# The seam between attention and experts: a low part ahead of stores, weights converted earlier, row blocks loaded apart

## The chip, the core and the metric

One core of a Trainium2 chip runs one program. The time is device microseconds of one execution; the kernel before took 829.93 us (median of 3 runs, 829.52 to 830.57).

## The reference, cut to what matters

An image patch embedding (32 images, 16 tokens each) is joined with 128 text tokens of 192 numbers per image; then come one causal attention layer with 12 heads and one mixture-of-experts layer, each after a layer norm and with a residual. What the change touches lies where the two layers meet:

```python
h = h + attention(layernorm(h))                  # softmax(Q K^T / 8, causal) V, 12 heads, W_O
x = layernorm(h)
probs = softmax(x @ Wr)                          # 8 experts, the 2 best of each token
topk_p, topk_i = top_k(probs, 2);  topk_p /= topk_p.sum(-1)
pos = place of the token in its expert's queue   # cumulative count over all tokens
keep = pos < 864                                 # capacity: 4608 tokens / 8 * 1.5
hidden = gelu(x @ w1[e] + b1[e]);  y = hidden @ w2[e] + b2[e]
h = h + sum over the token's experts of topk_p * keep * y
```

## The kernel before, in words

Tokens go through attention in 18 pairs of 128-row tiles: 2 pairs of image tokens and 16 of text tokens. Every engine has a list of small steps, written out by hand; `step_pe`, `step_dve`, `step_act`, `step_pool` and `step_sp` issue it, and an argument of a step (`residual(0)`, `low_r(1)`) says how many pairs back it works. The last steps (`s == TAIL`) have a list of their own, which finishes the last three pairs. Numbers are carried as two 16-bit parts: ScalarE (ACT) makes the high part with a copy, GpSimd (POOL) or VectorE (DVE) the low part as what is left, and TensorE (PE) multiplies both.

At the end of a pair, `merge` (PE) and `residual` (DVE) give `h1`; `norm_h` (DVE) normalizes it into `xn`, `high_r` (ACT) and `low_r` (POOL, L1647) split that into `rows`, PE transposes `rows`, `evac_r` (ACT, L1508, `x2t`) copies the result, and `router` (PE) and a chain of small DVE steps choose the experts. `send_to` (DVE, L1250) writes the addresses `sli`; it waits until the stores of the pair before have landed (semaphore `dsp`). `send` (POOL, L1655) then stores the pair's rows by these addresses into `xg_d` in DRAM, four stores a pair, and `send_img` (L1395) does it for image tokens.

When all stores have landed, SP loads an expert's 864 rows (7 blocks of 128, the last of 96) into `xg` (L1801, L1802). PE transposes two blocks at a time (`rows_t`, L1817, into `sps`), DVE copies them into `xgt` (`rows_e`, L1876), and `m_pe` multiplies: 12 groups of five matmuls of 432 columns (L1829), six for each half of the rows, with a GELU of each group on ACT (L1861) and the split of its result on ACT (L1866) and DVE (L1915), then the second layer (L1847). PE may run ahead of ACT's GELU by three groups. For later experts the rows are prepared in groups 7 to 10 of the expert before.

The weights of an expert arrive in `stage` as 32-bit numbers. `w1_hi`, `w2_hi` (ACT, L599, L615) and `w1_lo`, `w2_lo` (DVE, L603, L621) convert them; `b2r` (L2000, L2014) holds the second bias of all experts.

Of the kernel before, what the change touches and what calls it, by code (L numbers as in the profile page):

```python
# [29 lines left out]
F16 = mybir.dt.float16  # L30
# [7 lines left out]
P = 128  # L38
# [37 lines left out]
def build(nc, x, txt, gam, bet, wemb, bemb, wq, wk, wv, wo, wr, w1, b1, w2, b2, out):  # L76
# [4 lines left out]
    with ExitStack() as ctx:  # L81
# [500 lines left out]
            rid ond ash asl atp ata atv wod h1d st2 l2r l2n l2h l2l x2p x2e rtd dld erd mhd cud cpd sld sldi dspi dsp outd vil vst  # L582
            kcp kic lgd init chain pchain""".split()
        S = {n: sem(n) for n in names}
        names = "mchain w1d w2d b2d xld sel gtp gte w1hd w1ld w2hd w2ld f1d gld hhd hld f2d b2h b2l y2d add".split()
        S.update({n: sem("m_" + n) for n in names})


# [323 lines left out]
        def step_dve(v, ch, s, par):  # L912
# [322 lines left out]
            def address(off):  # L1235
# [4 lines left out]
                ch.done(v.scalar_tensor_tensor(sl[:, :, :], ix[:, :, :], float(CAP), pk2[:, :, :], ALU.mult, ALU.add), "sl")  # L1240
                ch.done(v.tensor_scalar(ov[:, :, :], pk2[:, :, :], float(CAP), 65536.0, ALU.is_ge, ALU.mult), "sl")

            def send_to(off):
                p = s - off
                if not live(p) or not isb(p):
                    return
                ch.after(v, "sl")
                ch.after(v, "row")
                wait(v, "dsp", 64 * (p - 2))
                v.tensor_tensor(sli[:, :, :], sl[:, :, :], ov[:, :, :], ALU.add).then_inc(S["sld"], 1)  # L1250
# [112 lines left out]
            else:  # L1363
# [15 lines left out]
                norm(0, 1); evac(0, 5); pick(2); start_at(1); norm_h(1); slot(2); address(2); evac(0, 6)  # L1379
                inv(0, 2); send_to(2); norm(0, 2); evac_a(0, 0); evac(0, 7); inv(0, 3); norm(0, 3); logits(1)  # L1380
                top(1); top_at(1); shift(1); chosen(1); one_hot(1); total(1); inv_total(1); shares(1)
                both(1); inv_both(1); fill(1); next_ids(1); evac_a(0, 1); residual(0); stats2(0); counted(1)
                aggr2(0); pick(1); var_h(0); slot(1); start_at(0); address(1); send_to(1); norm_h(0)
                logits(0); top(0); top_at(0); shift(0); chosen(0); one_hot(0); total(0); inv_total(0)
                shares(0); counted(0); both(0); pick(0); inv_both(0); slot(0); fill(0); address(0)
# [12 lines left out]
        def step_act(a, s, par):  # L1398
# [104 lines left out]
            def evac_r(off):  # L1503
                p = s - off
                if not live(p):
# [2 lines left out]
                a.activation(x2t[:, :, :].rearrange("p b (j c) -> p j b c", j=2),  # L1508
                             poh[:, 0:6 * P].rearrange("p (j b c) -> p j b c", j=2, b=3), ACT.Copy).then_inc(S["x2e"], 1)

            def exp_r(off):
                p = s - off
                if not live(p):
                    return
                wait(a, "dld", p + 1)
                a.activation(exr[:, :, :], dl[:, :, :], ACT.Exp).then_inc(S["erd"], 1)
# [51 lines left out]
            else:  # L1568
# [7 lines left out]
                cast(0, 3); cast_i(0, 3); evac_a(1, 1); high(0, 8); exp_r(2); high(0, 9); high_a(0, 0); exps(0, 4)  # L1576
                exps(0, 5); cast(0, 4); cast_i(0, 4); exps(0, 6); cast(0, 5); cast_i(0, 5); cast(0, 6); cast_i(0, 6)
                exps(0, 7); high_a(0, 1); cast(0, 7); cast_i(0, 7); evac_a(0, 0); high_r(1); high_a(0, 2); evac_r(1)
                high_a(0, 3); exp_r(1); evac_a(0, 1); high_r(0); evac_r(0); exp_r(0)

        def init_pool(g, c):

# [10 lines left out]
        def step_pool(g, s, par):  # L1593
# [72 lines left out]
            if s < TAIL:  # L1666
                low_i(2, 6)
                low_p(2, 7)
                low_i(2, 7)
                low_r(3)  # L1670
                send(4, 0, 0)
                low_p(1, 0)
                low_i(1, 0)
                low_p(1, 1)
                low_i(1, 1)
                low_a(2, 2)
                send(4, 0, 1)
                low_a(2, 3)
                low_p(1, 2)
                low_i(1, 2)  # L1680
                low_p(1, 3)
                low_i(1, 3)
                send_img(6, 0)
                inv_x(-1)
                send(4, 1, 0)
                low_x(-1)
                low_p(1, 4)
                low_i(1, 4)
                low_p(1, 5)
                low_i(1, 5)  # L1690
                low_a(1, 0)
                send(4, 1, 1)
                send_img(6, 1)
                inv_h(2)
                low_a(1, 1)
                low_p(1, 6)
            else:
                low_i(2, 6); low_i(2, 7); low_p(2, 7); low_r(3); low_p(1, 0); low_i(1, 0); low_p(1, 1); low_i(1, 1)
                low_a(2, 2); low_i(1, 2); low_p(1, 2); low_p(1, 3); low_i(1, 3); low_a(2, 3); send(4, 0, 0); send(4, 0, 1)
                low_p(1, 4); low_p(1, 5); low_i(1, 4); low_i(1, 5); send(4, 1, 0); send(4, 1, 1); low_a(1, 0); low_p(1, 6)  # L1700
                low_i(1, 6); low_p(1, 7); low_i(1, 7); low_a(1, 1); inv_h(2); low_r(2); low_p(0, 0); low_i(0, 0)
                low_i(0, 1); low_p(0, 1); low_a(1, 2); send(3, 0, 0); low_p(0, 2); low_a(1, 3); low_p(0, 3); low_i(0, 2)
                low_i(0, 3); send(3, 0, 1); send(3, 1, 0); low_i(0, 4); low_p(0, 4); send(3, 1, 1); low_a(0, 0); low_p(0, 5)
                low_i(0, 5); low_p(0, 6); inv_h(1); low_i(0, 6); low_a(0, 1); low_p(0, 7); low_i(0, 7); low_r(1)
                send(2, 0, 0); low_a(0, 2); send(2, 0, 1); low_a(0, 3); send_img(4, 0); send(2, 1, 0); send(2, 1, 1); send_img(4, 1)
                inv_h(0); send(1, 0, 0); send(1, 0, 1); low_r(0); send(1, 1, 0); send(1, 1, 1); send(0, 0, 0); send(0, 0, 1)
                send(0, 1, 0); send(0, 1, 1); send_img(0, 0); send_img(0, 1)

        def h_of(p):
# [81 lines left out]
        def m_sp(sp, t, par, prep, one, two):  # L1791
            if prep:
                n, place = t + 1, 1 - par
                if one and n > 1:
                    wait(sp, "w1hd", 3 * (n - 1))
                    wait(sp, "w1ld", 2 * (n - 1))
                    load_w1(sp, n, place)
                wait(sp, "xld", 32 * n)
                wait(sp, "gtp", NX * (n - 1))
                wait(sp, "sel", 4 * (n - 1))  # L1800
                sp.dma_start(xg[:, place, 0:FB, :], xg_d[bass.ds(n * CAP, FB * P), :].rearrange("(b p) n -> p b n", p=P)).then_inc(S["xld"], 16)  # L1801
                sp.dma_start(xg[0:CAP - FB * P, place, FB, :], xg_d[bass.ds(n * CAP + FB * P, CAP - FB * P), :]).then_inc(S["xld"], 16)  # L1802
                if one:
                    wait(sp, "w2hd", 2 * (n - 1))
                    wait(sp, "w2ld", 2 * (n - 1))
                    load_w2(sp, n, place)

        def m_pe(pe, t, par, prep, one, two):
            def rows_t(q):

                if q == 0:
                    wait(pe, "xld", 32 * (t + 2))
                wait(pe, "gte", NX * (t + 1) + q - 1)
                for b in range(2 * q, min(2 * q + 2, NB)):
                    for c in range(3):
                        o = xtb[q % 2][:, ((b % 2) * 3 + c) * P:((b % 2) * 3 + c) * P + BLK[b]]
                        mm = pe.transpose(o, xg[0:BLK[b], 1 - par, b, c * DH:(c + 1) * DH].bitcast(F16), ident[0:BLK[b], 0:BLK[b]])  # L1817
                mm.then_inc(S["gtp"], 1)

            if one:  # L1820
                wait(pe, "w1hd", 3 * (t + 1))
                wait(pe, "w1ld", 2 * (t + 1))
                wait(pe, "gte", NX * (t + 1))
            for q in range(NQ):
                if one:
                    hf, m = divmod(q, 6)
                    wait(pe, "gld", NQ * t + q - 2)
                    for n, (w, b, e) in enumerate(TERMS):
                        mm = pe.matmul(f1b[q % 3][:, 0:HALF], (w1h, w1l)[w][:, par, b, m * P:(m + 1) * P],  # L1829
# [2 lines left out]
                if q in F2AT and (one, two)[F2AT[q][0]]:  # L1832
# [15 lines left out]
                                           start=False, stop=n == 17)  # L1848
                            n += 1
                    mm.then_inc(S["f2d"], 1)  # L1850
                if prep and PREP0 <= q < PREP0 + NX:
                    rows_t(q - PREP0)

        def m_act(a, t, par, prep, one, two):
            for q in range(NQ):
# [14 lines left out]
                    w1_hi(a, t + 1, 1 - par, q - 4)  # L1870

        def m_dve(v, ch, t, par, prep, one, two):
            def rows_e(q):
                wait(v, "gtp", NX * (t + 1) + q + 1)
                for b in range(2 * q, min(2 * q + 2, NB)):
                    i = v.tensor_copy(xgt[:, 1 - par, :, b * P:b * P + BLK[b]],  # L1876
                                      xtb[q % 2][:, (b % 2) * 3 * P:((b % 2) * 3 + 3) * P].rearrange("p (c n) -> p c n", c=3)[:, :, 0:BLK[b]])
                i.then_inc(S["gte"], 1)

            def choose():  # L1880

                wait(v, "xld", 32 * (t + 1))
                wait(v, "add", 16 * NB * (t - 1))
                x_ = xg[:, par]
# [20 lines left out]
                                ALU.mult).then_inc(S["y2d"], 1)  # L1905

            if prep and not one:
                for q in range(NX):
                    rows_e(q)
            for q in range(NQ):  # L1910
                if one:
                    hf, m = divmod(q, 6)
# [11 lines left out]
                if q - 1 in F2AT and (one, two)[F2AT[q - 1][0]]:  # L1924
                    second(*F2AT[q - 1])
                if prep and one and PREP0 <= q < PREP0 + NX:
                    rows_e(q - PREP0)
        def m_pool(g, t, par, prep, one, two):
            if two:
                tt = t - 1  # L1930
# [41 lines left out]
        with nc.Block() as block:  # L1972
# [19 lines left out]
            @block.scalar  # L1992
            def _(a):
                run(lambda s, par: step_act(a, s, par))
                for b in range(3):
                    w1_hi(a, 0, 0, b)
                for z in range(2):
                    w2_hi(a, 0, 0, z)
                wait(a, "b2d", 16)
                a.activation(b2r[:, :, :], b2s, ACT.Copy).then_inc(S["b2h"], 1)  # L2000
                for b in range(3):
                    w1_hi(a, 1, 1, b)
                steps(a, lambda *b: m_act(a, *b))

            @block.vector
            def _(v):
                ch = Chain("chain")
                run(lambda s, par: step_dve(v, ch, s, par))
                for b in range(2):
                    w1_lo(v, 0, 0, b)  # L2010
                for z in range(2):
                    w2_lo(v, 0, 0, z)
                wait(v, "b2h", 1)
                v.tensor_tensor(b2r[64:P, :, :], b2s[64:P, :, :], b2r[64:P, :, :], ALU.subtract).then_inc(S["b2l"], 1)  # L2014
                for b in range(2):
# [30 lines left out]
```

## Time and profile before

| | us |
|---|---|
| median of 3 runs | 829.93 |
| profiled execution | 829.61 |
| its span | 827.5 |
| PE busy | 730.3 (88%) |
| DVE busy | 646.9 (78%) |
| ACT busy | 591.1 (71%) |
| POOL busy | 511.0 (62%) |

Attention ends and the experts begin near 600 us of the span. In 40 slices of 20.7 us, PE's busy tenths are 9 nearly everywhere but 8, 5, 0, 7 in slices 29 to 32, and the granted clock of TensorE, in tenths, is 8, 5, 7 in slices 30 to 32. The clock has two levels: 1.00 granted is 2.4 GHz, 0.50 is 1.2 GHz.

### The profile page before, as it was taken

Reading aid. Unit: us, or ns where it says so; the run is one execution under the profiler, and the core shown is the slowest. Engines: PE = TensorE matmul, PEld = TensorE weight load, DVE = VectorE, ACT = ScalarE, POOL = GpSimd, SP = SyncE. Lnnn points to the kernel's source line nnn. Section 1 sums busy time; section 2 is a strip of 40 time slices with the busy share of each in tenths; the row PEclk is TensorE's granted clock in tenths of the full one; section 3 lists DMA queues with packets and bytes.
Section 4 is the critical chain, followed back from the end, with each engine's and each line's share of the span. In section 5 each row is a group of like instructions: output and inputs, shape, how many; then the busy total and the mean of one; then the engine's idle time right before and its main releaser. Section 6 shows DMA issues by size and latency. Waiting matters only on the chain.

```text
span 827.5 us, 25417 instructions
## 1 busy us (share of the span) xinstructions
PE 730.3 (88%) x9539; PEld 606.4 (73%) x9539; DVE 646.9 (78%) x1848; ACT 591.1 (71%) x1383; POOL 511.0 (62%) x612
## 2 busy tenths in 40 slices
PE   3599489999999999999999999988507999999995
PEld 3599357888788888888888888876404777777774
DVE  6884378899999999999999999999653666666651
ACT  1866268888788888788888888876245767777761
POOL 7846425566577877677776777766660444445455
PEclk9799799999999999999999999999857999999998
DMA  8944113111012212121211214410005666665333
GB/s 281 232 131 90 47 59 105 36 38 39 14 45 51 57 27 53 49 54 39 57 49 48 49 43 101 122 41 16 26 3 162 136 144 147 144 146 94 34 31 35
DMA packets 97035, 63.60 MB, mean 77 GB/s; under 512 B 48047, under 2 KB 91548, under 8 KB 96657
## 3 DMA queue, kind: packets, MB, share of 16 engines
q1 hardware_dynamic: 85648, 51.24, 24.1%
q0 software_dynamic: 11264, 10.74, 8.2%
q8 instruction: 76, 1.25, 0.7%
q14 instruction: 47, 0.38, 0.2%
HBM read 39.60 MB, written 24.15 MB: 77 GB/s over the span
## 4 chain that ended last, share of the span: by engine, by line
PE 59%; DVE 13%; ACT 8%; issue 6%; POOL 2%; DMA 1%; POOLq 0%; ACTq 0%; DVEq 0%; SPq 0%
PE pj L686 9%; PE po L803 7%; PE pj L692 6%; PE pj L1829 5%; PE po L1847 4%; PE sps L725 4%; PE ptp L1847 4%; PE ops L1829 3%; DVE xn L1059 3%; PE po L792 2%; PE ptp L744 2%; PE ops L767 2%; PE ptp L745 2%; DVE nm L922 2%; PE sps L732 2%
## 5 line engine op out<-in xcount | busy, mean ns | idle before, releaser
L1936 POOL DMA_INDIRECT out<-y,tok x56 | 90.7, 1620 | 112.7 <-DVE y L1904 80.6
L1606 POOL TENSOR_TENSOR pl<-p,ph 128x384 f16<-128x384 f32 x144 | 131.8, 918 | 39.1 <-ACT ph L1448 37.3
L1430 ACT ACTIVATE p<-sps,nm 128x144 f32<-128x144 f32 (+1 forms) x432 | 129.3, 390 | 18.6 <-DVE nm L922 17.4
L1915 DVE TENSOR_TENSOR h<-g,h 128x432 f16<-128x432 f32 x96 | 58.4, 608 | 69.4 <-ACT h L1866 69.0
L686 PE MATMUL pj<-xt,wqkvh 128*128 128x256 f16 x648 | 107.3, 275 | 3.6 <-ACT xt L1484 1.6
L1655 POOL DMA_INDIRECT xg_d<-rows,sli x64 | 66.3, 1035 | 44.8 <-DVE sli L1250 34.6
L932 DVE COPY pt<-ptp 128x896 f16<-128x896 f16 (+1 forms) x144 | 85.8, 606 | 2.8 <-PE ptp L748 1.4
L960 DVE SCALAR_TENSOR_TENSOR qk<-pj,qk 128x512 f16<-128x512 f32 x108 | 73.4, 680 | 15.9 <-ACT qk L1413 15.1
L922 DVE TENSOR_REDUCE nm<-sps 128x3 f32<-128x432 f32 (+1 forms) x144 | 81.8, 589 | 2.4 <-PE sps L732 2.3
L686 PE MATMUL pj<-xt,wqkvl 128*128 128x256 f16 x432 | 83.1, 274 | 0.0
L1448 ACT ACTIVATE ph<-p 128x384 f16<-128x384 f32 x144 | 74.4, 537 | 11.1 <-PE ptp L748 9.3
L1615 POOL TENSOR_TENSOR a<-a 128x384 f16<-128x384 f32 x72 | 65.7, 913 | 18.5 <-ACT a L1458 17.6
L1413 ACT ACTIVATE qk<-pj 128x512 f16<-128x512 f32 x108 | 66.8, 619 | 13.5 <-PE pj L686 13.5
L686 PEld LDWEIGHTS pj<-xt,wqkvh 128*128 128x128 f16 x648 | 58.5, 98 | 16.7 <-ACT xt L1484 7.0
L803 PE MATMUL po<-woh,at 128*128 128x192 f16 x432 | 61.7, 252 | 5.4 <-DVE at L1015 5.4
L1861 ACT ACTIVATE g<-pj,b1t 128x432 f32<-128x432 f32 x64 | 39.3, 614 | 35.5 <-PE pj L1829 34.6
L744 PE MATMUL ptp<-ident,ph 128*128 128x128 f16 x432 | 62.8, 219 | 0.2
L745 PE MATMUL ptp<-ident,pl 128*128 128x128 f16 x432 | 62.7, 219 | 0.0
L1866 ACT ACTIVATE h<-g 128x432 f16<-128x432 f32 x96 | 54.0, 563 | 3.4
L803 PE MATMUL po<-wol,at 128*128 128x192 f16 x216 | 54.4, 252 | 0.0
L773 PE MATMUL ops<-v,pt 128*128 128x65 f16 x432 | 54.0, 192 | 0.1
L774 PE MATMUL ops<-v,pt 128*128 128x65 f16 x432 | 54.0, 193 | 0.0
(251 smaller groups left out, 2394.0 us busy)
## 6 DMA issues: line engine op xcount, KB each, us to landing
stage<-in_L_ffn_w SPq DMA_DIRECT2D x16, 384.0 KB, 6.5
xg_d<-zbuf SPq DMA_DIRECT2D x8, 588.0 KB, 6.2
xg<-xg_d SPq DMA_DIRECT2D x8, 588.0 KB, 4.3
stage<-in_L_ffn_w SPq DMA_DIRECT2D x8, 576.0 KB, 6.1
out<-h SPq DMA_DIRECT2D x36, 96.0 KB
vi<-vimg_d SPq DMA_DIRECT2D x192, 16.2 KB
hin<-in_txt SPq DMA_DIRECT2D x16, 192.0 KB, 2.9
hres<-in_txt SPq DMA_DIRECT2D x16, 192.0 KB, 3.0
```

Of the source, the lines that this page charges most:

```text
L686: mm = pe.matmul(bank[:, t * 256:(t + 1) * 256], (wqkvh, wqkvl)[w][:, b, c:c + P], xt[:, q, e, :], start=i == 0, stop=i == 4)
L744: pe.transpose(bank[:, r * P:(r + 1) * P], ph[:, u % 2, r, :], ident[:, :])
L745: mm = pe.transpose(bank[:, (3 + r) * P:(4 + r) * P], pl[:, u % 2, r, :], ident[:, :])
L803: mm = pe.matmul(po[:, j * D:(j + 1) * D], at[:, j, z, c, :], w[:, c, :], start=n == 0, stop=n == 17)
L922: v.tensor_reduce(nm[:, u % 2, :], sps[u % 2][:, 0:3 * SEQ].rearrange("p (r c) -> p r c", r=3)[:, :, lo:SEQ], X, ALU.max, negate=True).the ...
L932: v.tensor_copy(pt[:, u % 2, 0:n, :], ptp[u % 2][:, 0:n * P].rearrange("p (n c) -> p n c", n=n)).then_inc(S["ptv"], 1)
L960: v.scalar_tensor_tensor(qk[:, q, 1, n, :, :, IT:SEQ], bank[:, :].rearrange("p (t j c) -> p t j c", t=2, j=2), 1.0 / WS, qk[:, q, 0, n, :, ...
L1413: a.activation(qk[:, q, 0, n, :, :, IT:SEQ], bank[:, :].rearrange("p (t j c) -> p t j c", t=2, j=2), ACT.Copy, scale=1.0 / WS).then_inc(S[ ...
L1430: i = a.activation(p32[:, u % 2, r, lo:SEQ], sps[u % 2][:, r * SEQ + lo:(r + 1) * SEQ], ACT.Exp, bias=nm[:, u % 2, r:r + 1])
L1448: a.activation(ph[:, u % 2, :, :], p32[:, u % 2, :, IT:SEQ], ACT.Copy).then_inc(S["phd"], 1)
L1606: g.tensor_tensor(pl[:, u % 2, :, :], p32[:, u % 2, :, IT:SEQ], ph[:, u % 2, :, :], ALU.subtract).then_inc(S["pll"], 1)
L1936: g.indirect_dma_start(out, bass.IndirectOffsetOnAxis(ap=tok[0:n, 1 - par, u, :], axis=0), y2[0:n, 1 - par, u, :], None, compute_op=ALU.ad ...
```

## The change

Three edits, all at the seam.

1. On POOL `low_r(0)` stands ahead of the first two of the four stores of the pair before, and no longer behind them.
2. The conversion of expert 0's weights (and the high part of `b2r`) moves from behind the attention steps into them: on ACT (`first_hi`) behind `evac_a(0, 1)`, on DVE (`first_lo`) ahead of `residual(0)`. The high part of expert 1's `w1` moves between `high_r(0)` and `evac_r(0)`. DVE then waits for all stores to `xg_d` before it makes the low part of `b2r` and of expert 1's `w1`.
3. An expert's rows are loaded in three DMAs, not two: blocks 0 and 1 (semaphore `xla`), blocks 2 to 5 and block 6 (`xld`). PE's first matmuls of expert 0 wait for the copies of blocks 0 to 3 alone; blocks 4 and 5 are transposed after its second group of matmuls, block 6 after its fourth. The second half's first matmuls wait for all copies.

```diff
@@ first conversions, ACT and DVE @@
+            def first_lo():
+                for b in range(2):
+                    w1_lo(v, 0, 0, b)
+                for z in range(2):
+                    w2_lo(v, 0, 0, z)
-                both(1); inv_both(1); fill(1); next_ids(1); evac_a(0, 1); residual(0); stats2(0); counted(1)
+                both(1); inv_both(1); fill(1); next_ids(1); evac_a(0, 1); first_lo(); residual(0); stats2(0); counted(1)
+            def first_hi():
+                for b in range(3):
+                    w1_hi(a, 0, 0, b)
+                for z in range(2):
+                    w2_hi(a, 0, 0, z)
+                wait(a, "b2d", 16)
+                a.activation(b2r[:, :, :], b2s, ACT.Copy).then_inc(S["b2h"], 1)
-                high_a(0, 3); exp_r(1); evac_a(0, 1); high_r(0); evac_r(0); exp_r(0)
+                high_a(0, 3); exp_r(1); evac_a(0, 1); first_hi(); high_r(0)
+                for b in range(3):
+                    w1_hi(a, 1, 1, b)
+                evac_r(0); exp_r(0)
@@ step_pool @@
-                inv_h(0); send(1, 0, 0); send(1, 0, 1); low_r(0); send(1, 1, 0); send(1, 1, 1); send(0, 0, 0); send(0, 0, 1)
+                inv_h(0); low_r(0); send(1, 0, 0); send(1, 0, 1); send(1, 1, 0); send(1, 1, 1); send(0, 0, 0); send(0, 0, 1)
@@ m_sp @@
+                wait(sp, "xla", 16 * n)
                 wait(sp, "xld", 32 * n)
...
-                sp.dma_start(xg[:, place, 0:FB, :], xg_d[bass.ds(n * CAP, FB * P), :].rearrange("(b p) n -> p b n", p=P)).then_inc(S["xld"], 16)
+                for b, e, landed in ((0, 2, "xla"), (2, FB, "xld")):
+                    sp.dma_start(xg[:, place, b:e, :], xg_d[bass.ds(n * CAP + b * P, (e - b) * P), :]
+                                 .rearrange("(b p) n -> p b n", p=P)).then_inc(S[landed], 16)
@@ m_pe @@
-            def rows_t(q):
-
+            def rows_t(q, n):
                 if q == 0:
-                    wait(pe, "xld", 32 * (t + 2))
-                wait(pe, "gte", NX * (t + 1) + q - 1)
+                    wait(pe, "xla", 16 * (n + 1))
+                if q == 1:
+                    wait(pe, "xld", 32 * (n + 1))
+                wait(pe, "gte", NX * n + q - 1)
...
-                wait(pe, "gte", NX * (t + 1))
+                wait(pe, "gte", NX * t + 2)
...
+                    if q == 6:
+                        wait(pe, "gte", NX * (t + 1))
...
-                if prep and PREP0 <= q < PREP0 + NX:
-                    rows_t(q - PREP0)
+                if prep and PREP0 <= q < PREP0 + (NX if one else 2):
+                    rows_t(q - PREP0, t + 1)
+                if t == 0 and q in (1, 3):
+                    rows_t(2 + q // 2, 0)
@@ m_dve @@
             if prep and not one:
-                for q in range(NX):
-                    rows_e(q)
+                for q in range(2):
+                    rows_e(q, 0)
...
+                if t == 0 and q in (0, 2):
+                    rows_e(2 + q // 2, 0)
@@ behind the attention steps @@
-                for b in range(3):
-                    w1_hi(a, 0, 0, b)
...
-                for b in range(2):
-                    w1_lo(v, 0, 0, b)
-                for z in range(2):
-                    w2_lo(v, 0, 0, z)
+                wait(v, "dsp", 64 * (NPAIR - NPAIR_A))
+                wait(v, "dspi", 16 * 8)
                 wait(v, "b2h", 1)
```

On ACT, behind the last pair's `evac_a(0, 1)` (`at`), the kernel before has the last pair's router steps first and all conversions behind them:

```order
L1492 ACTIVATE at<-po 128x768 [waits atp]
L1501 ACTIVATE rows<-xn 128x2x192 [waits dsp,l2n]
L1508 ACTIVATE x2t<-po 128x2x3x128 [waits x2p]
L1516 ACTIVATE exr<-dl 128x16 [waits dld]
L599 ACTIVATE w1h<-stage 128x768 [waits m_w1d] x3
L615 ACTIVATE w2h<-stage 128x576 [waits m_w2d] x2
L2000 ACTIVATE b2r<-zbuf 128x1536 [waits m_b2d]
L599 ACTIVATE w1h<-stage 128x768 [waits m_w1d] x3
```

The changed kernel, in the same place (L1507 and L1514 are the L1501 and L1508 of before):

```order
L1498 ACTIVATE at<-po 128x768 [waits atp]
L599 ACTIVATE w1h<-stage 128x768 [waits m_w1d] x3
L615 ACTIVATE w2h<-stage 128x576 [waits m_w2d] x2
L1523 ACTIVATE b2r<-zbuf 128x1536 [waits m_b2d]
L1507 ACTIVATE rows<-xn 128x2x192 [waits dsp,l2n]
L599 ACTIVATE w1h<-stage 128x768 [waits m_w1d] x3
L1514 ACTIVATE x2t<-po 128x2x3x128 [waits x2p]
L1530 ACTIVATE exr<-dl 128x16 [waits dld]
```

Six conversions moved ahead of `rows`, and three more stand between `rows` and `x2t`.

On PE, where the first expert begins, the kernel before transposes all blocks (21 transposes) ahead of the first matmul:

```order
L1817 MATMUL sps<-ident,xg 128x128 [waits m_xld]
L1817 MATMUL sps<-ident,xg 128x128 x11
L1817 MATMUL sps<-ident,xg 128x128 [waits m_gte]
L1817 MATMUL sps<-ident,xg 128x128 x5
L1817 MATMUL sps<-ident,xg 128x96 [waits m_gte]
L1817 MATMUL sps<-ident,xg 128x96 x2
L1829 MATMUL pj<-xgt,w1h 128x432 [waits m_gte,m_w1ld,m_w1hd]
L1829 MATMUL pj<-xgt,w1h 128x432 x2
L1829 MATMUL pj<-xgt,w1l 128x432 x2
L1829 MATMUL pj<-xgt,w1h 128x432 x3
L1829 MATMUL pj<-xgt,w1l 128x432 x2
```

The changed kernel, in the same place (L1838 and L1852 are the L1817 and L1829 of before):

```order
L1838 MATMUL sps<-ident,xg 128x128 [waits m_xla]
L1838 MATMUL sps<-ident,xg 128x128 x5
L1838 MATMUL sps<-ident,xg 128x128 [waits m_xld]
L1838 MATMUL sps<-ident,xg 128x128 x5
L1852 MATMUL pj<-xgt,w1h 128x432 [waits m_gte,m_w1ld,m_w1hd]
L1852 MATMUL pj<-xgt,w1h 128x432 x2
L1852 MATMUL pj<-xgt,w1l 128x432 x2
L1852 MATMUL pj<-xgt,w1h 128x432 x3
L1852 MATMUL pj<-xgt,w1l 128x432 x2
L1838 MATMUL sps<-ident,xg 128x128 [waits m_gte]
L1838 MATMUL sps<-ident,xg 128x128 x5
```

Twelve transposes stay ahead of the first matmul; six stand behind the second group of five, and the last three behind the fourth.

## Rows read from the trace of the kernel before


**Rows 1.** Busy time by window: PE, PEld, DVE, ACT, POOL, then granted clock, DMA

```profile
610.00:620.00 10.00, 0.00 (x0) 0.00 (x0) 6.92 (x9) 3.94 (x5) 7.62 (x6) 0.50 0.02 3
620.00:630.00 10.00, 4.15 (x26) 2.71 (x27) 2.08 (x7) 0.00 (x0) 0.00 (x0) 0.50 0.66 183
```

**Rows 2.** Busy time by window, the expert stage

```profile
645.00:815.00 170.00, 168.15 (x1543) 129.01 (x1541) 105.98 (x264) 116.87 (x202) 84.42 (x52) 1.00 0.53 101
```

**Rows 3.** Chain of waits, 600 to 640 us: start, us, what

```profile
602.46 0.94 POOL rows L1647
...
608.79 0.17 DVE sli L1250
...
618.17 2.18 DMA xg_d<-rimg,slia
620.42 0.38 SPq L1801
620.84 4.11 DMA xg<-xg_d
625.00 0.84 PE sps L1817 x6
...
628.38 3.76 PE pj L1829 x10
...
637.90 0.33 PE sps L1817 x6
```

**Rows 4.** ACT in order of time: start, us, what, [idle before <-releaser]

```profile
600.30 0.52 ACT L1501 ACTIVATE rows<-xn 128x384 f16<-128x384 f32 x1 [9.22 <-DVE xn L1059]
604.37 0.81 ACT L1508 ACTIVATE x2t<-po 128x768 f16<-128x768 f16 x1 [3.55 <-PE po L817]
...
606.93 2.29 ACT L599 ACTIVATE w1h<-stage 128x768 f16<-128x768 f32 x3
...
610.27 1.47 ACT L2000 ACTIVATE b2r<-zbuf 128x1536 f16<-128x1536 f32 x1
```

**Rows 5.** DVE in order of time, same columns

```profile
596.89 0.56 DVE L1024 SCALAR_TENSOR_TENSOR h<-po,hres 128x384 f32<-128x384 f32 x1 [4.34 <-PE po L803]
...
610.16 1.88 DVE L603 SCALAR_TENSOR_TENSOR w1l<-stage,w1h 128x768 f16<-128x768 f32 x2
611.96 1.42 DVE L621 SCALAR_TENSOR_TENSOR w2l<-stage,w2h 128x576 f16<-128x576 f32 x2
613.41 1.75 DVE L2014 TENSOR_TENSOR b2r<-zbuf,b2r 64x1536 f16<-64x1536 f32 x1
615.20 1.83 DVE L603 SCALAR_TENSOR_TENSOR w1l<-stage,w1h 128x768 f16<-128x768 f32 x2
```

**Rows 6.** POOL in order of time, same columns

```profile
598.74 0.72 POOL L1631 TENSOR_TENSOR rstd<-ve,halfc 128x2 f32<-128x2 f32 x1 [3.65 <-DVE ve L1049]
600.06 1.12 POOL L1655 DMA_INDIRECT xg_d<-rows,sli  x1 [0.60 <-issue]
...
604.85 0.97 POOL L1655 DMA_INDIRECT xg_d<-rows,sli  x1 [0.30 <-issue]
609.78 0.97 POOL L1655 DMA_INDIRECT xg_d<-rows,sli  x1 [3.96 <-DVE sli L1250]
611.05 0.98 POOL L1655 DMA_INDIRECT xg_d<-rows,sli  x1 [0.30 <-issue]
612.33 1.23 POOL L1655 DMA_INDIRECT xg_d<-rows,sli  x1 [0.30 <-issue]
613.86 2.15 POOL L1655 DMA_INDIRECT xg_d<-rows,sli  x1 [0.30 <-issue]
616.32 1.55 POOL L1395 DMA_INDIRECT xg_d<-rimg,slia  x1 [0.30 <-issue]
```

**Rows 7.** DMA issues of the page: KB each, median us to landing

```profile
hin<-in_txt SPq DMA_DIRECT2D x16, 192.0 KB, 2.9
```

**Rows 8.** Busy time by window, where the clock rises

```profile
632.00:633.00 1.00, 1.00 (x6) 0.50 (x5) 0.04 (x1) 0.97 (x3) 0.00 (x0) 0.77 1.00 227
```

More of the change, by code:

```diff
@@ L584, in build @@
         S = {n: sem(n) for n in names}
-        names = "mchain w1d w2d b2d xld sel gtp gte w1hd w1ld w2hd w2ld f1d gld hhd hld f2d b2h b2l y2d add".split()
+        names = "mchain w1d w2d b2d xla xld sel gtp gte w1hd w1ld w2hd w2ld f1d gld hhd hld f2d b2h b2l y2d add".split()
         S.update({n: sem("m_" + n) for n in names})
@@ L1816, in rows_t @@
                         o = xtb[q % 2][:, ((b % 2) * 3 + c) * P:((b % 2) * 3 + c) * P + BLK[b]]
-                        mm = pe.transpose(o, xg[0:BLK[b], 1 - par, b, c * DH:(c + 1) * DH].bitcast(F16), ident[0:BLK[b], 0:BLK[b]])
+                        mm = pe.transpose(o, xg[0:BLK[b], n % 2, b, c * DH:(c + 1) * DH].bitcast(F16), ident[0:BLK[b], 0:BLK[b]])
                 mm.then_inc(S["gtp"], 1)
@@ L1872, in m_dve, with rows_e @@
         def m_dve(v, ch, t, par, prep, one, two):
-            def rows_e(q):
-                wait(v, "gtp", NX * (t + 1) + q + 1)
+            def rows_e(q, n):
+                wait(v, "gtp", NX * n + q + 1)
                 for b in range(2 * q, min(2 * q + 2, NB)):
-                    i = v.tensor_copy(xgt[:, 1 - par, :, b * P:b * P + BLK[b]],
+                    i = v.tensor_copy(xgt[:, n % 2, :, b * P:b * P + BLK[b]],
                                       xtb[q % 2][:, (b % 2) * 3 * P:((b % 2) * 3 + 3) * P].rearrange("p (c n) -> p c n", c=3)[:, :, 0:BLK[b]])
@@ L1880, in choose @@
             def choose():
+                wait(v, "xla", 16 * (t + 1))
                 wait(v, "xld", 32 * (t + 1))
@@ L1926, in m_dve @@
                 if prep and one and PREP0 <= q < PREP0 + NX:
-                    rows_e(q - PREP0)
+                    rows_e(q - PREP0, t + 1)
+                if t == 0 and q in (0, 2):
+                    rows_e(2 + q // 2, 0)
         def m_pool(g, t, par, prep, one, two):
@@ L1994, in _ @@
                 run(lambda s, par: step_act(a, s, par))
-                for b in range(3):
-                    w1_hi(a, 0, 0, b)
-                for z in range(2):
[L1998 to L2002, printed above, removed]
                 steps(a, lambda *b: m_act(a, *b))
@@ L2008, in _ @@
                 run(lambda s, par: step_dve(v, ch, s, par))
-                for b in range(2):
-                    w1_lo(v, 0, 0, b)
-                for z in range(2):
-                    w2_lo(v, 0, 0, z)
+                wait(v, "dsp", 64 * (NPAIR - NPAIR_A))
+                wait(v, "dspi", 16 * 8)
                 wait(v, "b2h", 1)
```

## Prediction

> **What bounds the kernel now.** I read the busy time by window first. From 610 to 628 us TensorE does next to nothing: 0.00 of the first ten microseconds, 4.15 of the next ten, at a granted clock of 0.50 [rows 1]. From 645 to 815 us it is busy 168.15 of 170 at full clock [rows 2]. So the expert stage runs at TensorE's pace, and it ends earlier by as much as its first matmul comes earlier, less what is added to its matmuls. What that first matmul waits for is in the chain of waits [rows 3]: the low part of the last pair's normalized rows (POOL, 602.46), the router, the store addresses `sli` (DVE, 608.79), six stores on POOL, the last landing 2.18 us after its start at 618.17, the load of the first expert's rows (SP, 620.42), four batches of transposes with their copies from 625.00, and the first matmul at 628.38. ACT meanwhile waits 9.22 us ahead of 600.30 [rows 4], DVE 4.34 us ahead of 596.89 [rows 5]; the weights that they convert after 606.93 could lie there. The profiled execution took 829.61 us (span 827.5), 0.32 under the median of 829.93: I work out a difference in the first and set it on the second.
>
> **Part 1, the low part ahead of the stores.** `low_r(0)` needs the ACT row that ends at 600.30 + 0.52 = 600.82 [rows 4], yet starts at 602.46 [rows 3], behind two stores that begin at 600.06 [rows 6]. In front of them it starts at about 600.90, 1.56 earlier. ACT's `x2t`, at 604.37 before, would come at 602.81, but three `w1h` instructions (2.29 us [rows 4]) now stand between `high_r(0)` and it, from about 600.75 to 603.0: the router gains 1.4, not 1.56, and `sli` would move from 608.79 to 607.4. It can't: `send_to` (L1250) waits until all four stores of the pair before have landed, as `sli` is one buffer, and these now follow `low_r`. It ends at about 601.84; at the stores' pitch of 1.28 (611.05 to 612.33 [rows 6]) the fourth starts at 602.0 + 3 x 1.28 = 605.85, 1.0 later than its 604.85, and lands, by the 2.18 of the chain [rows 3], at 608.03. So the wait on the router gives way to the landing of those stores, and `sli` gains 608.79 - 608.05, about **0.75**. Ends: 1.4 if they land sooner, and a loss of 0.4 if that landing is as late as one store's issue was (2.15 instead of 0.97, 1.2 later).
>
> **Part 2, conversions.** For the first expert they take ACT 606.93 to 610.27 + 1.47, 4.8 us [rows 4], and DVE 1.88 + 1.42 = 3.3 us [rows 5]. Put after `evac_a(0,1)` they run on ACT from 591.1 to 595.9, against the 600.30 at which `high_r(0)` gets its input, and on DVE from 592.55 to 595.9, against the 596.89 at which the merge frees `residual(0)`; DVE's spare is 1.0 us, and what it overran would be lost in full. Cost nothing. POOL sits idle for 3.65 us ahead of 598.74 [rows 6], so its three stores in that stretch may grow by that. That DVE is not held by such a store shows at 609.78: it runs to 610.75, and the `w1l` pair starts at 610.16 inside it and takes its 1.88 [rows 5, 6]. The Trainium skill, "SBUF — State Buffer", "SBUF: two separate sides", has it the other way: VectorE and GpSimd share a pair of ports, and whoever starts first shuts the other out for a whole instruction. By that two stores of 0.97 us would push the conversions past 596.89 (rival (e)); by the row, nothing.
>
> What it gives is on POOL: of the last six stores, three took 1.23, 2.15 and 1.55 us, where the others took 0.97 [rows 3, 6]. Each slow one starts inside a DVE instruction that reads two tensors from SBUF, and ends 0.84 to 0.9 us after that one's end: 616.01 against the `b2r` row's 613.41 + 1.75 = 615.16, 617.87 against the last `w1l`'s 615.20 + 1.83 = 617.03 [rows 5, 6]. After the change DVE holds nothing there: `w1l`, `w2l` are done and `b2r` waits for the stores' landing. Gain 1.23 + 2.15 + 1.55 - 3 x 0.97 = **2.0**; ends 0 and 2.0. The added wait holds up `b2r` and two `w1l`, 1.75 + 1.83 = 3.6 us [rows 5], and behind them the first copy of transposed rows. With the last landing at 618.17 - 0.75 - 2.0 + 2.18 = 617.6 they end at 621.2.
>
> **Part 3, two blocks apart.** SP issues at 617.65 instead of 620.42. The first piece is 2 blocks of 128 rows of 784 bytes, 196 KB; the nearest row, `hin` with 192 KB, lands after 2.9 us [rows 7], so at 620.55. Six transposes (0.84 at the low clock [rows 3]) end at 621.4, when DVE has just come free. The second piece has to land too before the first matmul, since its half of the columns spans four blocks. Before, all had landed 4.53 us after the first issue (620.42 to 620.84 + 4.11 [rows 3]); one more issue (0.42, the distance of those two) adds between 0 and 0.42: 622.4. Of the 3.38 us from 625.00 to 628.38 for four batches, one batch and its copy remain behind the landing, about half: 1.65. First matmul at 624.05. From issue to matmul that is 6.4 instead of 7.96, **1.55** gained (ends 1.1 and 1.9).
>
> The other two batches (six transposes and three) move between the first matmuls and lengthen a stretch that TensorE bounds. At the clock's upper level six take 0.33 [rows 3], so together 0.5; at the lower 0.84 + 0.42 = 1.26. Before, the clock rose at 632.46 (0.77 granted from 632 to 633 [rows 8]), 4.1 us after the first matmul, within the third group of five matmuls. As the first two groups take 3.76 [rows 3], the first batch falls around the rise. I take **0.8 lost**; ends 0.5 and, if the clock rises only 7.5 us after the first matmul (as long as it took from the transposes at 625.00), 1.26 + 3.4 / 2 = 3.0.
>
> Later experts only get one more issue on SP and waits on counts reached long before; cost nothing, as TensorE waits for neither.
>
> **Sum.** 0.75 + 2.0 + 1.55 - 0.8 = 3.5 us less: 826.1 for the profiled execution, **826.4** on the median.
>
> **Rivals.**
> (a) The slow stores are slow of themselves. For it: the store at 611.05 took 0.98 although DVE's `w1l` pair ran from 610.16 to 612.04 [rows 5, 6]; against it, that one starts where the first of the pair ends, and all three slow ones end by the same distance. Then part 2 gives nothing: 829.93 - 1.5 = 828.4.
> (b) The clock rises later, as the transposes break up the first matmuls. From 625.00 on two batches were followed by no rise before 632.46 [rows 3, 8]. Were the rise put off by the 1.26 us of the two batches, to 5.4 us after the first matmul, part 3 would lose 1.26 + 1.3 / 2 = 1.9: 827.5.
> (c) Slower: the clock fails to rise in the first expert, because its matmuls now start in pieces with waits on `gte` and `xld` between them. Each microsecond at the lower level costs half of one. Without the 0.8 the change gains 4.3; after 1.26 for the batches, it takes (4.3 - 1.26) x 2 = 6.1 us past 628.15 to lose all, so it decides from a rise at 634.2 on. At 638 it would be 829.93 - 4.3 + 1.26 + 4.9 = 831.8. For it: the clock was low for all of 610 to 632 [rows 1, 8]; against it: from 624 on no wait of TensorE is left but those for ACT that it had before.
> (d) The time comes back later, as the accumulating stores of each expert pace the stage: 829.9. Against it: 168.15 of 170 [rows 2].
> (e) POOL's stores hold DVE's moved conversions: 2 x 0.97 less the 1.0 to spare is 0.9, so 827.3. Against it the row at 609.78, for it that slow stores show the two engines to be in each other's way [rows 5, 6].
>
> **How the numbers follow.** Forecast 0.68 (825.2 to 827.6), (a) 0.12, (b) 0.08, (e) 0.04, (c) 0.04, (d) 0.04. The range is 825.0 to 828.6: below, a router freed in full (0.65 more) and the load's better end; above, it takes in (a), (b) and (e). What a measurement here can tell from no change is about 0.2%, 1.66 us, so faster means under 828.27: the forecast, (b), (e) and half of (a), 0.86; same, half of (a) and (d), 0.10; slower 0.04.
>
> **What would show it.** `low_r` starts by 601.0 and `x2t` by 603.1; `sli` at about 608 with its wait on the stores and not on the router; the last six stores all at 0.97 to 1.0, the last started by 615.5; no large DVE instruction between `slia` and the landing, and `residual(0)` still at 596.9; the first copy of rows at 621.4 without waiting for DVE; the first matmul at 624, the clock up by 628 to 629. Wrong would be slow stores beside an idle DVE, `sli` before 607.6, or a first matmul after 626.

## The result, and the profile after

The changed kernel took 826.81 us (median of 14 runs, 825.21 to 829.2) beside 830.36 for the kernel before (14 runs): ratio 0.995, 95% interval 0.9936 to 0.9964. The profiled execution took 826.39 (span 824.5). Forecast: 826.4.

Single executions of the kernel before lie up to 5.6 us apart; the two profiles of the changed kernel (this one and e11) differ by 2.0 us, all of it ahead of `residual(0)`, so I count from there. `residual(0)` is the first step behind the last merge. It starts at 596.89 before [rows 5] and at 597.44 after; 0.52 of these 0.55 us are there at 588 already, ahead of the first moved step. DVE after, in order of time (start, us, what, idle before and its releaser):

```profile
592.99 1.81 DVE L603 SCALAR_TENSOR_TENSOR w1l<-stage,w1h 128x768 f16<-128x768 f32 x2
594.72 1.42 DVE L621 SCALAR_TENSOR_TENSOR w2l<-stage,w2h 128x576 f16<-128x576 f32 x2
597.44 0.56 DVE L1024 SCALAR_TENSOR_TENSOR h<-po,hres 128x384 f32<-128x384 f32 x1 [1.30 <-PE po L803]
...
608.79 0.16 DVE L1256 TENSOR_TENSOR sli<-sl,ov 128x4 int32<-128x4 f32 x1 [0.82 <-DMA xg_d<-rows,sli]
...
618.42 1.75 DVE L2032 TENSOR_TENSOR b2r<-zbuf,b2r 64x1536 f16<-64x1536 f32 x1 [8.18 <-DMA xg_d<-rimg,slia]
620.21 1.82 DVE L603 SCALAR_TENSOR_TENSOR w1l<-stage,w1h 128x768 f16<-128x768 f32 x2
622.22 0.62 DVE L1901 COPY xgt<-sps 128x384 f16<-128x384 f16 x2 [0.18 <-PE sps L1838]
```

The conversions of [rows 5] at 610.16 and 611.96 now stand ahead of `residual(0)`, which waits 1.30 us for PE and not for them. `sli` now waits for the landing of the pair before. POOL after, same columns:

```profile
593.36 1.42 POOL L1672 DMA_INDIRECT xg_d<-rows,sli  x1 [0.30 <-issue]
595.08 1.23 POOL L1401 DMA_INDIRECT xg_d<-rimg,slia  x1 [0.30 <-issue]
599.29 0.72 POOL L1648 TENSOR_TENSOR rstd<-ve,halfc 128x2 f32<-128x2 f32 x1 [2.97 <-DVE ve L1049]
601.45 0.91 POOL L1664 TENSOR_TENSOR rows<-xn,rows 128x384 f16<-128x384 f32 x1 [1.44 <-ACT rows L1507]
602.52 1.04 POOL L1672 DMA_INDIRECT xg_d<-rows,sli  x1 [0.17 <-issue]
...
609.78 0.97 POOL L1672 DMA_INDIRECT xg_d<-rows,sli  x1 [2.37 <-DVE sli L1256]
611.05 0.97 POOL L1672 DMA_INDIRECT xg_d<-rows,sli  x1 [0.30 <-issue]
...
616.17 0.97 POOL L1401 DMA_INDIRECT xg_d<-rimg,slia  x1 [0.30 <-issue]
```

The last six stores take 0.97 or 0.98 each, where three of [rows 6] took 1.23, 2.15 and 1.55. The two that now lie beside the moved conversions are the long ones (1.42, 1.23), and POOL's 2.97 us of idle time behind them swallow that. The chain of waits after:

```profile
606.44 2.23 DMA xg_d<-rows,sli
...
608.79 0.17 DVE sli L1256
...
616.17 2.18 DMA xg_d<-rimg,slia
...
618.42 0.38 SPq L1820
618.84 0.47 SPq L1820
619.35 3.48 DMA xg<-xg_d
622.88 0.84 PE sps L1838 x6
...
624.51 3.75 PE pj L1852 x10
628.26 0.64 PE sps L1838 x6
628.90 1.34 PE ops L1852 x5
```

The load's issue comes at 618.42 instead of 620.42 and the first matmul at 624.51 instead of 628.38 [rows 3]; six transposes (0.64) now stand among the matmuls. Busy time by window, columns as in [rows 1]:

```profile
610.00:620.00 10.00, 0.00 (x0) 0.00 (x0) 1.78 (x3) 0.00 (x0) 5.62 (x6) 0.50 0.07 9
620.00:630.00 10.00, 7.14 (x33) 3.85 (x34) 4.16 (x10) 3.38 (x5) 0.00 (x0) 0.52 0.82 249
629.00:630.00 1.00, 1.00 (x5) 0.49 (x4) 0.92 (x3) 0.97 (x3) 0.00 (x0) 0.68 1.12 347
645.00:815.00 170.00, 168.16 (x1550) 129.57 (x1548) 105.16 (x262) 115.68 (x200) 85.00 (x53) 1.00 0.52 96
```

TensorE does 7.14 us of work from 620 to 630 where it did 4.15 [rows 1]; the expert stage is as full as before (168.16 of 170, 168.15 in [rows 2]). A granted 0.68 from 629 to 630 puts the clock's rise (0.50 to 1.00) at 629.64, 5.1 us after the first matmul; by [rows 8] it was 4.1.

Every run below had a profile, cut here at the same five points: start of `residual(0)`, start of `sli`, issue of the first load of rows, first matmul, end of the span (us). "Low" is how long the clock stays at 0.50 behind the first matmul, "rest" is "to end" less half of that, as a group of five matmuls takes about 1.8 us there and 0.91 at 1.00:

| kernel | residual at | to `sli` | to load | to first matmul | to end | sum | low | rest |
|---|---|---|---|---|---|---|---|---|
| before | 596.89 | 11.90 | 11.63 | 7.96 | 199.12 | 230.61 | 4.09 | 197.08 |
| changed | 597.44 | 11.35 | 9.63 | 6.09 | 199.99 | 227.06 | 5.12 | 197.43 |
| e11, changed, again | 599.46 | 11.37 | 9.63 | 6.06 | 199.98 | 227.04 | 5.15 | 197.41 |
| e1, no hold | 597.79 | 11.19 | 11.07 | 5.76 | 199.49 | 227.51 | 4.27 | 197.36 |
| e2, low part behind | 597.00 | 11.79 | 9.61 | 5.75 | 199.95 | 227.10 | 5.13 | 197.39 |
| e3, one load | 599.41 | 11.32 | 9.62 | 7.91 | 199.14 | 227.99 | 4.17 | 197.06 |
| e4, two `sli` | 601.52 | 10.43 | 9.62 | 5.67 | 199.26 | 224.98 | 3.73 | 197.40 |
| e5, 48 matmuls | 601.05 | 11.22 | 9.62 | 6.25 | 200.36 | 227.45 | 5.98 | 197.37 |
| e6, batches later | 597.60 | 11.50 | 9.64 | 5.69 | 200.07 | 226.90 | 5.44 | 197.35 |
| e7, e4 + 46 matmuls | 601.71 | 10.44 | 9.61 | 6.27 | 199.17 | 225.49 | 3.31 | 197.52 |
| e8, e4 + idle filled | 597.08 | 10.44 | 9.62 | 5.74 | 198.32 | 224.12 | 0 | 198.32 |
| e9, e8 + table early | 597.33 | 10.42 | 9.62 | 5.73 | 197.40 | 223.17 | 0 | 197.40 |
| e10, e4 + table early | 596.14 | 10.44 | 9.63 | 5.84 | 198.85 | 224.76 | 2.92 | 197.39 |

From before to changed: 0.55 + 2.00 + 1.87 gained, 0.87 lost, 3.55 in all. The rest is 197.1 in the two kernels with one load (before, e3) and 197.35 to 197.52 in all with the split but e8. So in all but e8 the stretch behind the first matmul differs by half of its low clock and by the split's transposes, 0.3 us; e8 has 0.9 us of another cause.

### The profile page after: what moved, and what is told of

Its sections match the earlier page's. It is cut to its first block, busy times and chain, and to the rows that moved or that the text cites. A ratio compares the mean times of both kernels' runs of the same rounds, so it can differ in the third digit from the quotient of the medians.

```text
span 824.5 us, 25454 instructions
## 1 busy us (share of the span) xinstructions
PE 731.2 (89%) x9539; PEld 607.3 (74%) x9539; DVE 646.8 (78%) x1848; ACT 591.0 (72%) x1383; POOL 509.6 (62%) x612
## 3 DMA queue, kind: packets, MB, share of 16 engines
q1 hardware_dynamic: 85776, 51.24, 23.9%
## 4 chain that ended last, share of the span: by engine, by line
PE 59%; DVE 12%; ACT 7%; issue 6%; POOL 2%; DMA 1%; POOLq 0%; DVEq 0%; ACTq 0%; SPq 0%
PE pj L686 9%; PE po L803 7%; PE pj L692 6%; PE pj L1852 6%; PE po L1870 5%; PE ptp L1870 4%; PE sps L725 4%; PE ops L1852 3%; DVE xn L1059 3%; PE po L792 2%; PE ptp L744 2%; PE ops L767 2%; PE ptp L745 2%; DVE nm L922 2%; PE sps L732 2%
```

## The experiments

Ratios are to the kernel before, with 95% intervals.

**e1: VectorE's hold taken away.**

```diff
-                wait(v, "dsp", 64 * (NPAIR - NPAIR_A))
-                wait(v, "dspi", 16 * 8)
```

> The changed kernel without VectorE's wait for the last stores' landing, so that the last expert's first conversions (b2r's low half and the second w1l) run beside the stores again; all else stays. Theory (the prediction's term of 2.0 us): the stores that lie beside these two-input VectorE instructions take up to 1.9 us instead of 0.97, so one or two of the last six are long, the last one starts and lands 0.9 to 1.9 us later than 616.17, and the first matmul and the end of the kernel come 0.9 to 2 us later than in the changed kernel. Rival (a), the stores are slow of themselves and VectorE's hold is not what made them even: all six stay at 0.97 and the time is that of the changed kernel.

Ratio 0.9979 (0.996 to 0.9999), above the changed kernel's 0.995, though the intervals touch. POOL and DVE of this run:

```profile
611.24 1.82 POOL L1672 DMA_INDIRECT xg_d<-rows,sli  x1 [0.31 <-issue]
613.37 1.55 POOL L1672 DMA_INDIRECT xg_d<-rows,sli  x1 [0.30 <-issue]
...
610.46 1.75 DVE L2030 TENSOR_TENSOR b2r<-zbuf,b2r 64x1536 f16<-64x1536 f32 x1
612.25 1.83 DVE L603 SCALAR_TENSOR_TENSOR w1l<-stage,w1h 128x768 f16<-128x768 f32 x2
```

Two stores are long again; each ends 0.84 or 0.85 us after the end of a DVE instruction that it lies beside (613.06 after 612.21, 614.92 after 614.08). From `sli` to the load: 11.07 instead of 9.63, 1.44 lost, as the theory said; rival (a) falls. ACT does nothing there in e1 or in the changed kernel, so its moved conversions are not needed to explain the slow stores. The sum shows only 0.45 of it: `sli` came 0.16 sooner, the load was 0.33 shorter, and the clock rose sooner after the first matmul (4.3 us), which is worth 0.4 of the 0.50 behind it.

**e2: the low part back behind two stores.**

```diff
-                inv_h(0); low_r(0); send(1, 0, 0); send(1, 0, 1); send(1, 1, 0); ...
+                inv_h(0); send(1, 0, 0); send(1, 0, 1); low_r(0); send(1, 1, 0); ...
```

> The changed kernel with the last pair's low part put back behind the first two of the four stores of the pair before; conversions and load as changed. Theory: the router's result then comes two stores (2 x 1.28 us) less early and the stores land one low part (0.9 to 1.4 us) earlier, so sli is released by the router's chain again and not by the landing: sli 0.4 to 0.9 us later, counted from the first residual, and the kernel as much. Rival: moving the low part was worth its whole 1.4 us, and its undoing costs 1.4. Third: nothing, since sli waits for the same stores in either order.

Ratio 0.9955 (0.9934 to 0.9976). `sli` comes 0.44 later and no longer waits for a landing:

```profile
608.61 0.26 DVE L1273 TENSOR_TENSOR selt<-tb,seli 128x64 f32<-128x64 f32 x1
608.79 0.15 DVE L1256 TENSOR_TENSOR sli<-sl,ov 128x4 int32<-128x4 f32 x1
```

The theory holds at `sli`, at its low end. The time shows nothing, as the load happened to take 0.34 less here.

**e3: one load again.**

```diff
-                for b, e, landed in ((0, 2, "xla"), (2, FB, "xld")):
+                for b, e, landed in ((0, FB, "xla"),):
...
-                if t == 0 and q in (1, 3):
-                    rows_t(2 + q // 2, 0)
```

> The changed kernel with the first expert's six row blocks in one load and all their transposes ahead of the first matmul, as before the change; low part and conversions as changed. Theory: the first matmul comes 1.55 (forecast) to 1.87 us (measured between the two kernels) later, the fourth group gains back about 0.9 of it, since no batches stand among the matmuls then, and the kernel is 0.7 to 0.9 us slower than the changed one. Rival: the split gains nothing at the fourth group, because what it brings forward is run at the lower clock: 0.

Ratio 0.9974 (0.9956 to 0.9992). TensorE, in order of time:

```profile
624.90 2.58 PE L1837 MATMUL sps<-ident,xg 128*128 128x128 f16 x21 [16.19 <-DMA xg<-xg_d]
628.26 1.24 PE L1851 MATMUL pj<-xgt,w1h 128*128 128x432 f16 x3 [0.78 <-DVE xgt L1898]
```

All 21 transposes stand ahead of the first matmul, as before the change: 7.91 instead of 6.09, and 199.14 instead of 199.99 behind it. Together 0.93 lost (1.82 against 0.85 and small rests): the split gains a net 0.9 or so, as said.

**e4: two buffers for `sli`.**

```diff
-                wait(v, "dsp", 64 * (p - 2))
-                v.tensor_tensor(sli[:, :, :], sl[:, :, :], ov[:, :, :], ALU.add)...
+                wait(v, "dsp", 64 * (p - 3))
+                v.tensor_tensor(sli[:, q, :, :], sl[:, :, :], ov[:, :, :], ALU.add)...
```

> The changed kernel with two buffers for sli, so that its writing waits for the stores of two pairs back and no longer for the landing of the pair before (608.67 in the changed kernel's trace). Theory: sli's inputs are ready at 607.95, so sli, the last six stores and all that follows come 0.7 to 0.85 us earlier, and the kernel is that much faster. Rival: POOL or another chain holds the first of the six stores, and the time stays.

Ratio 0.9941 (0.992 to 0.9962). `sli` comes 0.92 earlier. So moving the low part sped up the router by 11.79 - 10.43 = 1.36 us; the landing withheld 0.92 of it. The sum is 2.08 lower, more than that: the clock rose 3.7 us after the first matmul here (0.70 of the 0.73 behind it), and the load was 0.42 shorter. The ratio alone cannot be told from the changed kernel's.

**e5 and e7: matmuls between merge and rows.**

```diff
+                for _ in range(48):
+                    pe.matmul(ptp[1][:, :].bitcast(F32), ident[:, :], rowmask[:, 0:4, :]..., start=True, stop=True)
```

> The changed kernel with 48 matmuls of 128x512 on TensorE between the merge's last products and the landing of the rows; their result is used nowhere. The rows bring TensorE into the first groups at the lower clock (1.2 GHz), which rises 5.1 us after the first matmul. Theory: with TensorE kept at work the granted clock is at its higher level when the first transposes start, the first groups take 0.91 us each instead of 1.88 and the batches half, and the kernel is 2.5 to 3.5 us faster. Rival: ScalarE's activations, which follow each group, then set the pace of the first expert and give back half or more; 0 to 1.5 us. Against both: if the 48 last beyond the rows' landing (621.4), they delay the first matmul by what they overrun.

> The changed kernel with two buffers for sli and 46 of the matmuls whose result is used nowhere. If the wait for the landing is worth 0.7 to 0.85 us and the clock 2.5 to 3.5, and neither hides the other, the kernel is 3.2 to 4.3 us faster than the changed one, 822.5 to 823.6. Rival: the load of the rows is the same end for both and the two gains do not add.

Ratios 0.9945 (0.9926 to 0.9964) and 0.9929 (0.9905 to 0.9952): e5 gained nothing over the changed kernel, e7 nothing that can be told over e4 (its profile is 0.51 longer). e5 by window:

```profile
618.00:622.00 4.00, 4.00 (x20) 1.80 (x19) 0.10 (x1) 0.00 (x0) 2.00 (x3) 1.00 0.04 8
622.00:627.00 5.00, 1.10 (x11) 0.52 (x10) 4.02 (x5) 0.00 (x0) 0.00 (x0) 1.00 0.47 136
627.00:628.00 1.00, 0.33 (x6) 0.16 (x3) 0.62 (x2) 0.00 (x0) 0.00 (x0) 0.65 0.18 15
628.00:634.00 6.00, 5.86 (x21) 2.83 (x22) 1.28 (x4) 3.54 (x5) 0.00 (x0) 0.50 1.00 305
```

The clock was up when the rows came, TensorE then had 1.10 us of work in 5, and the clock fell at 627.30, just ahead of the first matmul at 628.14. e7 went the same way (fall at 627.92, first matmul at 628.03). The theory did not see that gap.

**e6: the two batches later.**

```diff
-                if t == 0 and q in (1, 3):
-                    rows_t(2 + q // 2, 0)
+                if t == 0 and q in (3, 4):
+                    rows_t(q - 1, 0)
```

> The changed kernel with the third and fourth batch of transposes behind the fourth and fifth group of matmuls instead of behind the second and fourth. Rival (b) of the prediction, transposes among the first matmuls delay the clock's rise: the rise comes 4.1 us after the first matmul as before the change, and the kernel is 0.3 to 0.9 us faster. Theory: the rise comes when it comes, whatever stands between the matmuls (5.1 us after the first as in the changed kernel), and the time is the same to 0.4 us faster, because the batch then runs at the higher clock.

Ratio 0.9961 (0.9941 to 0.9982), no difference. Its row at the rise:

```profile
629.00:630.00 1.00, 1.00 (x4) 0.45 (x3) 0.61 (x1) 0.97 (x2) 0.00 (x0) 0.56 1.11 344
```

The rise is at 629.87, 5.44 us after the first matmul (624.43). With no transposes between the matmuls ahead of it, it came no sooner, so rival (b)'s cause falls.

**e8, e9, e10: the gap filled, and the table ahead of time.** e8 puts 51 such matmuls (result unused) ahead in e4's kernel, and 7 and 3 behind the first two batches; the longest gap left behind the 51 was 1.05 us, ahead of the first transposes. e9 and e10 (e10 without the matmuls) add:

```diff
+                a.activation(gsc[:, :], b1t[:, 0:1], ACT.Gelu)
```

> The changed kernel with two buffers for sli, 51 matmuls of 128x512 whose result is used nowhere between the merge and the rows' landing, and 7 and 3 more behind the first two batches of transposes, so that TensorE stands still no longer than about half a microsecond before the first matmul. In the two runs with such matmuls before, the clock was up when the rows landed and fell again in the 5 us up to the first matmul. Theory: without that idle stretch it stays up, and the first groups take 0.91 us each. The first matmul to the end of the span then takes less than in the changed kernel (199.99 us), but not by the 3.5 us of the groups: ScalarE's activations run end on end from the third group to the tenth (1.11 us a group, 630.36 to 638.13), so the gain is that of ScalarE's start, 0.9 us for the first group and 0.2 for the wait at the third: 198.8 to 199.0. Rival: the groups' time is the end's: 196.5 to 197.5. Against both: the clock falls all the same, 199.1 to 200.1.

> As the run before, and a Gelu of one column into a tile of its own on ScalarE right behind the last pair's Exp, so that the activation table for Gelu is loaded while ScalarE has nothing to do, and not behind the first group (1.28 us at 626.54 in the changed kernel). Theory: with the clock up ScalarE sets the pace of the first expert, and the table's 1.28 us come off whole: first matmul to end 197.5 to 197.8. Rival: TensorE sets the pace, and the table load is hidden: as the run before. If the clock falls again, 0 to 0.3 us.

> The changed kernel with two buffers for sli and the Gelu of one column ahead of time, without the added matmuls. Theory: at the lower clock the second and third group come 1.8 us apart and later than ScalarE's start, so ScalarE waits for TensorE instead of for its table: first matmul to end within 0.3 us of that with the table load (199.2 to 200.0 us, by the clock's rise). Rival: ScalarE's table load is on the path at either clock: 1.28 us less, 198.0 to 198.7.

Ratios 0.99 (0.9877 to 0.9924), 0.9895 (0.987 to 0.992), 0.9939 (0.9913 to 0.9965). ACT in the changed kernel:

```profile
626.54 1.28 ACT L1886 ACT_TABLE_LOAD   x1 [20.45 <-PE pj L1852]
627.84 0.62 ACT L1886 ACTIVATE g<-pj,b1t 128x432 f32<-128x432 f32 x1
...
630.36 0.62 ACT L1886 ACTIVATE g<-ops,b1t 128x432 f32<-128x432 f32 x1 [0.20 <-PE ops L1852]
...
638.13 0.61 ACT L1886 ACTIVATE g<-pj,b1t 128x432 f32<-128x432 f32 x1
```

in e8:

```profile
624.04 1.28 ACT L1893 ACT_TABLE_LOAD   x1 [18.30 <-PE pj L1857]
625.33 0.62 ACT L1893 ACTIVATE g<-pj,b1t 128x432 f32<-128x432 f32 x1
...
635.31 0.60 ACT L1893 ACTIVATE g<-pj,b1t 128x432 f32<-128x432 f32 x1
```

and in e9:

```profile
606.00 1.28 ACT L2031 ACT_TABLE_LOAD   x1
...
624.27 0.62 ACT L1894 ACTIVATE g<-pj,b1t 128x432 f32<-128x432 f32 x1 [16.77 <-PE pj L1858]
...
634.25 0.60 ACT L1894 ACTIVATE g<-pj,b1t 128x432 f32<-128x432 f32 x1
```

The last row of each is the tenth GELU: 13.62 us after the first matmul in the changed kernel, 12.43 in e8 (622.88), 11.15 in e9 (623.10). In e8 the clock stays up throughout, and the first groups take 0.91 us each. That takes 1.67 off the stretch to the end, where half of the changed kernel's 5.12 us at the low clock comes to 2.56. What is missing shows in the middle of the expert. The fifth and sixth group start 1.1 us after the one before (626.01, 627.11, 628.22), the pace of ScalarE's GELUs, and the seventh waits for a copy of rows that DVE makes behind a split, which waits for ScalarE. e8's DVE and PE:

```profile
628.79 0.61 DVE L1948 TENSOR_TENSOR h<-g,h 128x432 f16<-128x432 f32 x1 [0.50 <-ACT h L1898]
629.32 0.30 DVE L1908 COPY xgt<-sps 128x288 f16<-128x288 f16 x1
...
629.67 0.72 PE L1857 MATMUL pj<-xgt,w1h 128*128 128x432 f16 x3 [0.37 <-DVE xgt L1908]
```

e8's figure, 198.32, lies 0.5 below the theory's and 0.8 above the rival's. In e9 the table's 1.28 us give 0.92, then the chain runs on TensorE throughout; 197.40 is 0.1 under the theory, and the whole gain over the changed kernel, 2.59, is what the low clock cost. e10 (198.85) lies between both cases because its clock rose only 2.9 us after the first matmul. Less half of that it is 197.39, and e4, the same kernel without the early table, 197.40: at the lower clock the early table gave nothing, as the theory said, and not the rival's 1.28. e9, 822.74 us, beats both kernels.

**e11: the changed kernel again.**

> The changed kernel itself, a second profile of it. Open is whether the clock's rise 5.1 us after the first matmul and the 6.09 us from the load's issue to the first matmul belong to the change or scatter from one execution to the next. By scatter: the rise lies anywhere from 3.7 to 5.5 us after the first matmul and the load at 5.6 to 6.1, as in the runs with the same instructions there; the stretch from the first residual to sli stays at 11.2 to 11.5 and that from sli to the load's issue at 9.6. By the change (the batches of transposes put the rise off): 5.0 to 5.2 again.

Ratio 0.995 (0.9932 to 0.9969). All four stretches come back within 0.03 us, the rise again 5.2 us after the first matmul. So nothing scatters between these two profiles; that the batches put off the rise is what e6 speaks against.

## Why the prediction was right

The profile shows 3.55 us less where 3.5 was forecast. Parts 1 and 2 came by the mechanism that was told; that the sum fits so well is in part luck, as part 1 gave 0.2 less, part 3 gave 0.3 more and the batches cost what was said for another reason.

- **Part 1**, forecast 0.75, measured 0.55. As said, the landing took the router's place, only 0.2 later: 2.23 us from its store's start rather than 2.18, and 0.12 more up to `sli`. (`low_r` started at 601.45, not 600.90, but `residual(0)` is as much later.) e2 and e4 show both bounds: 1.36 on the router, 0.44 of it against the landing. The other 0.11 lie between the kernel before and e2, which both have the low part behind two stores; where they come from is open.
- **Part 2**, forecast 2.0, measured 2.00. e1 shows the cause: with `b2r` and expert 1's `w1l` beside the stores again, 1.44 was lost again. The Trainium skill, "SBUF — State Buffer", "SBUF: two separate sides", says that of a VectorE instruction with two SBUF inputs and a GpSimd instruction that reads SBUF whichever starts first shuts the other out. The runs agree for one direction, stores that wait for VectorE; for rival (e)'s they don't, as the `w1l` pair beside the store at 593.36 took 1.81 us, less than its 1.88 of [rows 5].
- **Part 3**, forecast 1.55, measured 1.87 (2.1 to 2.3 in e1, e2, e4, e6 and e8 to e10). All rows had landed after 622.83 - 618.42 = 4.4 us (the chain's 619.35 + 3.48), not 4.75, and sooner than the 4.53 of before: the further issue cost nothing. e3 undoes the split: 1.82 later, 0.85 of it regained behind the first matmul.
- **The batches**, forecast 0.8 lost, measured 0.87: here the number is luck. I left the rise at 4.1 us after the first matmul and priced the transposes at 0.5 and more. They cost 0.35 (rest 197.43 against 197.08), less than the lower end. The other 0.51 is half of a clock that rose 1.03 us later after the first matmul (5.12 against 4.09), for which the term had nothing unless the batches caused it, as in rival (b); e6 shows that they don't. ScalarE's GELUs run nearly end on end there, before and after, but e10 shows that they cost nothing while the clock is low at first; in e8, with the clock up, 0.92.
- Rivals (c) and (d) fall: the clock rose at 629.64, and the 3.55 us last to the end of the span.

Left open: what decides when the clock rises (below), and why the load is 0.3 us longer in both profiles of the changed kernel than in e1, e2, e4 and e6, and longer still in e5 and e7.

## What to carry to other kernels

When a step is moved ahead of a queue of stores, look for who waits for these stores to land: here a single-buffered address tile kept two thirds of the gain. Keep VectorE's two-input instructions off the stretch where GpSimd issues stores on the path. And ahead of a stage at a full clock, price the idle engine's start (its clock, its table) by the engine that paces the stage.

## What the runs showed of the hardware

- The rise of TensorE's clock did not keep its distance to the first matmul: where it came behind it, it came 2.9 to 6.0 us behind (column "low"). Counted from the fall of the clock at the end of attention (1.00 to 0.50), the kernels without added matmuls fall into three groups. The fall is read from these rows, of the kernel before (0.87 granted, so at 601.7) and of the changed one (0.66, so at 602.3):

```profile
601.00:602.00 1.00, 0.00 (x0) 0.00 (x0) 0.00 (x0) 0.00 (x0) 0.70 (x2) 0.87 0.03 2
602.00:603.00 1.00, 0.49 (x6) 0.53 (x6) 0.00 (x0) 1.00 (x3) 0.83 (x2) 0.66 0.00 0
```

  The low clock then lasted 27.3 us in the changed kernel, e11, e1, e2, e4 and e6, with the first matmul anywhere from 21.9 to 23.6 us behind the fall; 30.7 before and in e3 (first matmul at 26.6); 23.9 in e10 (at 21.0). So e1's first matmul, 0.85 later behind the fall than the changed kernel's, did not move the rise, and about half of the delay was regained as less time at the low clock. And a first matmul 4.4 us earlier, as in the change, brought the rise only 3.4 forward. What decides between the three groups is not shown.
- In e5 the clock was up when the rows came and fell after 5 us with 1.10 us of work; in e8, with the gap filled, it held.
- The table load took 1.28 us and the next activation began within 0.02 us of its end. The Trainium skill, "ScalarE: Activation LUTs", "What ACT_TABLE_LOAD costs", puts 2.66 us on a switch, a drain included. No run here shows a drain behind the load, and hiding the load gave 0.92.
